# Query and key stacks split by head parity over two partition ranges, and the score matmuls of a step taken from opposite ranges

### What is the reference?

```python
Q = (hidden_states @ Wq.T).reshape(b, t, h, d)
latent_k = hidden_states @ Wk_down.T
q_lat = jnp.einsum('bthd,hdl->bthl', Q, q_to_latent)
logits = jnp.einsum('bthl,bsl->bhts', q_lat, latent_k) / math.sqrt(l)
logits = jnp.where(causal[None, None], logits, jnp.float32(-1e+30))
attn = jax.nn.softmax(logits, axis=-1)
ctx_lat = jnp.einsum('bhts,bsl->bhtl', attn, latent_v)
heads = jnp.einsum('bhtl,hld->bthd', ctx_lat, v_up)
x = _layernorm(x + heads.reshape(b, t, h * d) @ Wout.T)
# then x = _layernorm(x + experts(x)), the top 2 of 8 experts per row
```

### Which lines change?

Even heads now lie on partitions 0 to 50 and odd heads on 64 to 114, each with its own 48 part rows and three maximum rows, so a stack has 8 head slots along its free axis in place of 16 and the padding rows are gone. A unit's score matmuls use heads of one parity and its maximum matmuls heads of the other. Each stack load becomes six DMAs of half-length rows, and each maximum row two. `small` now runs ahead of the score unit. GpSimd clears the future blocks in five operations a quad, not six. The weights' columns are ordered by parity, and the three clears of a stack are one memset.

```diff
-MAX_ROW = 96
+MAX_ROW = 48
+HALF = 64
...
-        q_stack = [sb(f"q_stack{i}", [P, H, T], BF16) for i in range(STACK)]
-        k_stack = [sb(f"k_stack{i}", [P, H, T], BF16) for i in range(STACK)]
+        q_stack = [sb(f"q_stack{i}", [P, G, T], BF16) for i in range(STACK)]
+        k_stack = [sb(f"k_stack{i}", [P, G, T], BF16) for i in range(STACK)]
...
-        TRI = 6
+        TRI = 5
...
-        def clear_stacks(eng, i):
-
-            for stack in (q_stack[i], k_stack[i]):
-                eng.memset(stack[0:MAX_ROW].rearrange("p h t -> p (h t)").bitcast(FP32), 0.0).then_inc(s_zero[i], 1)
-            eng.wait_ge(s_zero[i], 2)
-            eng.memset(k_stack[i][MAX_ROW:P].rearrange("p h t -> p (h t)").bitcast(FP32), BF16_ONES).then_inc(s_zero[i], 1)
-            eng.wait_ge(s_zero[i], 3)
+        def ones_in_stack(eng, i):
+
+            eng.memset(k_stack[i][:].rearrange("p g t -> p (g t)").bitcast(FP32), BF16_ONES).then_inc(s_zero[i], 1)
...
-                sp.wait_ge(s_zero[b.buf], 3)
+                sp.wait_ge(s_zero[b.buf], 1)
                 wait(sp, s_sc, exps(b.plus(-STACK), QUADS - 1, EB - 1))
-                for first, part, n in rows:
-                    dst = stack[first * D:(first + n) * D].rearrange("p h t -> p (h t)")
-                    if w == 0:
-                        src = parts[part:part + 1].rearrange("o d h t -> o d (h t)").broadcast_to([n, D, H * T])
-                    else:
-                        src = parts[part:part + n].rearrange("o d h t -> (o d) (h t)")
-                    sp.dma_start(dst, src).then_inc(s_stk[b.buf], 16)
+                for e in range(2):
+                    for first, part, n in rows:
+                        at = HALF * e + first * D
+                        dst = stack[at:at + n * D].rearrange("p g t -> p (g t)")
+                        if w == 0:
+                            src = parts[part:part + 1, :, G * e:G * (e + 1)].rearrange("o d g t -> o d (g t)")\
+                                .broadcast_to([n, D, G * T])
+                        else:
+                            src = parts[part:part + n, :, G * e:G * (e + 1)].rearrange("o d g t -> o d (g t)")
+                        sp.dma_start(dst, src).then_inc(s_stk[b.buf], 16)
 
...
-                        sp.dma_start(q_stack[nxt.buf][MAX_ROW + p:MAX_ROW + p + 1].rearrange("o h (i t) -> o (h i) t", i=TT),
-                                     max_parts[:, p, :]).then_inc(s_nmd[nxt.buf], 16)
+                        for e in range(2):
+                            at = HALF * e + MAX_ROW + p
+                            sp.dma_start(q_stack[nxt.buf][at:at + 1].rearrange("o g (i t) -> o (g i) t", i=TT),
+                                         max_parts[G * TT * e:G * TT * (e + 1), p, :]).then_inc(s_nmd[nxt.buf], 16)
...
-                bank, kk, pr = score[:, k % 2], k % 5, k // 5
+                bank, e, v = score[:, k % 2], k % 2, k // 2
+                lo = HALF * e
                 ks, qs = k_stack[b.buf], q_stack[b.buf]
                 R = MAX_ROW + PARTS
 
-                def mm(c0, j, h, start):
-                    return pe.matmul(bank[:, c0:c0 + T - P * j], ks[0:R, h, P * j:P * j + P], qs[0:R, h, P * j:T],
-                                     start=start, stop=True, skip_group_check=True)
-                h0 = QUAD * g + 2 * pr
-                if kk < 2:
-                    last = mm(0, 0, h0 + kk, True)
-                elif kk < 4:
-                    mm(0, 3, h0 + kk - 2, True)
-                    last = mm(P, 1, h0 + kk - 2, False)
+                def mm(c0, j, pr, start):
+                    return pe.matmul(bank[:, c0:c0 + T - P * j], ks[lo:lo + R, HP * g + pr, P * j:P * j + P],
+                                     qs[lo:lo + R, HP * g + pr, P * j:T], start=start, stop=True, skip_group_check=True)
+                if v == 4:
+                    mm(0, 2, 0, True)
+                    last = mm(2 * P, 2, 1, False)
+                elif v % 2:
+                    mm(0, 3, v // 2, True)
+                    last = mm(P, 1, v // 2, False)
                 else:
-                    mm(0, 2, h0, True)
-                    last = mm(2 * P, 2, h0 + 1, False)
+                    last = mm(0, 0, v // 2, True)
                 last.then_inc(s_sc, 1)
 
             def max_bank(b, g, k):
 
                 n = maxes(b, g, k // 2)
                 if k == 0 and g == 0:
-                    pe.wait_ge(s_stk[b.buf], 6 * 16 * (b.round + 1))
+                    pe.wait_ge(s_stk[b.buf], 12 * 16 * (b.round + 1))
...
-                bank, kk, pr = maxs[:, (g * MB + k // 2) % 2, k % 2], k % 5, k // 5
+                e, v = 1 - k % 2, k // 2
+                lo = HALF * e
+                bank = maxs[:, (g * MB + v) % 2, e]
                 ks, qs = k_stack[b.buf], q_stack[b.buf]
 
-                def mm(c0, i, h, start):
-                    pe.matmul(bank[:, c0:c0 + P * (i + 1)], qs[0:MAX_ROW, h, P * i:P * i + P],
-                              ks[0:MAX_ROW, h, 0:P * (i + 1)], start=start, stop=False, skip_group_check=True)
+                def mm(c0, i, pr, start):
+                    pe.matmul(bank[:, c0:c0 + P * (i + 1)], qs[lo:lo + MAX_ROW, HP * g + pr, P * i:P * i + P],
+                              ks[lo:lo + MAX_ROW, HP * g + pr, 0:P * (i + 1)], start=start, stop=False,
+                              skip_group_check=True)
 
                 def mask(cols, n):
                     return pe.matmul(cols, ident_bf[:], ahead[:, 0:n], start=False, stop=True, skip_group_check=True)
-                h0 = QUAD * g + 2 * pr
-                if kk < 2:
-                    mm(0, 3, h0 + kk, True)
-                    last = mask(bank[:, 3 * P:4 * P], 1)
-                elif kk < 4:
-                    mm(0, 2, h0 + kk - 2, True)
-                    mm(3 * P, 0, h0 + kk - 2, False)
+                if v == 4:
+                    mm(0, 1, 0, True)
+                    mm(2 * P, 1, 1, False)
+                    last = mask(bank.rearrange("p (r t) -> p r t", r=2)[:, :, P:2 * P], 2)
+                elif v % 2:
+                    mm(0, 2, v // 2, True)
+                    mm(3 * P, 0, v // 2, False)
                     last = mask(bank[:, 2 * P:4 * P], 2)
                 else:
-                    mm(0, 1, h0, True)
-                    mm(2 * P, 1, h0 + 1, False)
-                    last = mask(bank.rearrange("p (e t) -> p e t", e=2)[:, :, P:2 * P], 2)
+                    mm(0, 3, v // 2, True)
+                    last = mask(bank[:, 3 * P:4 * P], 1)
                 if k % 2:
                     last.then_inc(s_msc, 1)
...
                     for k in range(EB):
+                        small(b, g, k)
                         if b.exists:
                             score_unit(b, g, k)
-                        small(b, g, k)
                         if mb.exists:
```

More of the change, by code:

```diff
@@ L80, in build @@
     HP = QUAD // 2
+    G = H // 2
     EB = 10
@@ L155, in build @@
         qk_rest = [sb("q_rest", [P, T]), sb("k_rest", [P, T])]
-        q_stack = [sb(f"q_stack{i}", [P, H, T], BF16) for i in range(STACK)]
-        k_stack = [sb(f"k_stack{i}", [P, H, T], BF16) for i in range(STACK)]
+        q_stack = [sb(f"q_stack{i}", [P, G, T], BF16) for i in range(STACK)]
+        k_stack = [sb(f"k_stack{i}", [P, G, T], BF16) for i in range(STACK)]
         v_aug = sb("v_aug", [P, STACK, TT * H * 2 * D + CT - 2 * D])
-        part_max = sb("part_max", [P, QUADS * HP, 5, 4])
+        part_max = sb("part_max", [P, 3, 2, G * 4])
         row_max = sb("row_max", [P, H, TT])
@@ L441, in _ @@
             pool.memset(padding[:, E + 1:E + 2], NOWHERE).then_inc(s_const, 1)
-            clear_stacks(pool, 0)
+            ones_in_stack(pool, 0)
             def step(b):
@@ L446, in step, with clear_future @@
                 if isinstance(b.num, int) and 0 < far.num < STACK:
-                    clear_stacks(pool, far.num)
-                def clear_future(g, pr):
+                    ones_in_stack(pool, far.num)
+                def clear_future(g, v):
                     pt = probs[:, g % 2]
[L452 to L464, removed]
+                    units = pt[:, 2 * v:2 * v + 2]
+                    if v == 4:
+                        blocks = units.rearrange("p u (r t) -> p u r t", r=2)[:, :, :, 0:P]
+                        pattern = [[0, 2], [0, 2], [1, P]]
+                    elif v % 2:
+                        blocks = units[:, :, 0:2 * P].rearrange("p u (i t) -> p u i t", i=2)
+                        pattern = [[0, 2], [0, 2], [1, P]]
+                    else:
+                        blocks, pattern = units[:, :, 0:P], [[0, 2], [1, P]]
+                    if b.exists:
+                        wait_apart(pool, s_exp, exps(b, g, 2 * v + 1), s_passed_pool)
+                        pool.affine_select(out=blocks, in_=blocks, compare_op=ALU.is_ge, fill=0.0, base=0,
+                                           pattern=pattern, channel_multiplier=-1).then_inc(s_tri, 1)
```

(68 more changed lines are left out.)

### Where does the old version spend its time?

How to read it: one execution, slowest core, us unless ns; L and a number is a source line. 1 busy time by engine, 2 the same in 40 slices (tenths; PEclk the granted TensorE clock), 3 DMA queues, 4 the chain that set the end, 5 groups by cost and what they waited for, 6 DMA issues and landing times. The chain is left out here.

```text
span 1333.3 us, 24578 instructions
## 1 busy us (share of the span) xinstructions
PE 951.2 (71%) x6815; PEld 500.0 (38%) x6816; DVE 728.1 (55%) x1753; ACT 600.3 (45%) x1355; POOL 565.2 (42%) x757
## 2 busy tenths in 40 slices
PE   2438669669696866969678696798733999999910
PEld 1214325234252433424233352343221666656600
DVE  2456437557575565757557485575224455554554
ACT  1106436355363534635355363555601555555536
POOL 7023123335253442525344263455532555555561
PEclk9969779889797878979898797899956999999955
DMA  3133142323433333342333423232226522222286
GB/s 76 39 61 65 32 90 71 91 77 75 90 76 81 87 77 81 71 97 70 81 94 76 90 77 89 81 67 53 55 75 191 140 75 74 75 74 68 70 207 174
DMA packets 125030, 113.23 MB, mean 85 GB/s; under 512 B 21755, under 2 KB 112381, under 8 KB 123408
## 3 DMA queue, kind: packets, MB, share of 16 engines
q1 hardware_dynamic: 116496, 95.15, 30.8%
q0 software_dynamic: 8448, 16.93, 3.8%
HBM read 67.51 MB, written 44.25 MB: 84 GB/s over the span
## 5 line engine op out<-in xcount | busy, mean ns | idle before, releaser
L697 ACT ACTIVATE probs<-score 128x512 f32<-128x512 f32 x640 | 367.0, 599 | 426.3 <-PE score L526 425.5
L829 DVE TENSOR_REDUCE part_max<-maxs 128x8 f32<-128x1024 f32 x320 | 388.3, 1220 | 212.6 <-PE maxs L554 211.2
L550 PE MATMUL maxs<-k_stack,q_stack 96*128 96x512 bf16 (+3 forms) x1024 | 259.3, 317 | 212.9 <-DVE part_max L829 146.5
L460 POOL TENSOR_SCALAR_AFFINE_SELECT probs<-probs 128x256 f32<-128x256 f32 (+1 forms) x384 | 183.3, 487 | 492.5 <-ACT probs L697 490.6
L526 PE MATMUL score<-q_stack,k_stack 99*128 99x512 bf16 (+3 forms) x1024 | 254.3, 311 | 22.0 <-DMA q_stack<-max_parts 12.3
L590 PE MATMUL attn<-probs,v_aug 128*32 128x512 f32 (+3 forms) x2048 | 212.9, 491 | 9.9 <-POOL probs L460 7.5
L550 PEld LDWEIGHTS maxs<-k_stack,q_stack 96*128 96x128 bf16 x1024 | 99.8, 102 | 261.0 <-DVE part_max L829 167.9
L1088 POOL DMA_INDIRECT expert_results<-res,res_to x136 | 133.6, 982 | 124.7 <-DVE res_to L1217 86.0
L554 PE MATMUL maxs<-ahead,ident_bf 128*128 128x256 bf16 (+1 forms) x640 | 168.8, 264 | 0.0
L526 PEld LDWEIGHTS score<-q_stack,k_stack 99*128 99x128 bf16 x1024 | 85.9, 99 | 213.1 <-ACT probs L697 101.2
L478 POOL DMA_INDIRECT expert_rows<-image,row_i x128 | 127.2, 994 | 43.3 <-issue 27.9
(11 more groups left out here) (151 smaller groups left out, 994.3 us busy)
## 6 DMA issues: line engine op xcount, KB each, us to landing
rows<-expert_rows SPq DMA_DIRECT2D x136, 65.0 KB
ya<-expert_results SPq DMA_DIRECT2D x32, 256.0 KB, 5.0
parts_q<-q_parts SPq DMA_DIRECT2D x48, 128.0 KB, 2.4
parts_k<-k_parts SPq DMA_DIRECT2D x48, 128.0 KB, 3.1
q_stack<-parts_q SPq DMA_DIRECT2D x16, 384.0 KB
k_stack<-parts_k SPq DMA_DIRECT2D x16, 384.0 KB
heads<-heads_out SPq DMA_DIRECT2D x64, 72.0 KB
x_in<-_attn_hidden_states_dram SPq DMA_DIRECT2D x16, 256.0 KB, 3.2
```

The costliest lines, as they stand in the source:

```text
L460: pool.affine_select(out=blocks, in_=blocks, compare_op=ALU.is_ge, fill=0.0, base=0, pattern=pattern, channel_multiplier=-1).then_inc(s_tr ...
L550: pe.matmul(bank[:, c0:c0 + P * (i + 1)], qs[0:MAX_ROW, h, P * i:P * i + P], ks[0:MAX_ROW, h, 0:P * (i + 1)], start=start, stop=False, ski ...
L697: act.activation(probs[:, g % 2, k, :], score[:, k % 2], ACT.Exp).then_inc(s_exp, 1)
L829: dve.tensor_reduce(flat[:, first:first + 8], maxs[:, (g * MB + m) % 2].rearrange("p c (i t) -> p (c i) t", t=P), AX.X, ALU.max)\
```

### How fast was the old version?

| what | value |
|---|---|
| median of 3 executions | 1340.12 us (1338.07 to 1344.56) |
| span of the profiled execution | 1333.3 us |
| its own time | not listed apart from the three, 1344.56, 1338.07 and 1340.12 us |
| TensorE matmul busy | 951.2 us, 71% |
| VectorE busy | 728.1 us, 55% |
| ScalarE busy | 600.3 us, 45% |
| GpSimd busy | 565.2 us, 42% |
| hardware DMA queue | 95.15 MB, 30.8% of 16 engines |

### What did the forecast say?

The prediction took TensorE to bound the running stretches, with a DMA-bound stall once a batch. From 1340 us it took 53 us for overlap and added 5 us for issues: 1292 us, range 1215 to 1355.

### Did it help?

Run time went up by 1.6%.

The changed kernel took 1366.76 us (median of 4 executions, 1354.39 to 1376.60), the kernel before 1340.86 us beside it. It is slower by 25.9 us between the medians; the ratio is 1.0162, 95% interval 1.0112 to 1.0211. Ratios with an interval leave out slow runs, here the one of 1376.60 us, while medians have all runs. The forecast was 1292 us. The profiled execution took 1366.79 us for a span of 1364.9 us.

A forecast was written before the change was run, and what follows sets the result against it.

The forecast's parts named there:

- TensorE bounds the running stretches: Attention's running stretches: TensorE busy for all 5.00 us of one, ScalarE 4.38, VectorE 3.88; each batch also has a stall.
- Score and maximum product run side by side on two ranges of rows: In each unit, row ranges should overlap as `attend`'s column ranges do; the pair cost one step each of 0.22 us.
- Each unit (score, maximum and mask product) sheds up to 0.22 us of TensorE: 40 units a batch, half counted, about 0.8 of that: 3.5 us a batch, 53 us over 15 batches.
- The doubled issues cost 5 us: Stack loads: six issues for three, 2.25 us more, mostly hidden; charged 0.3 us a batch, 5 us.
- The strongest counter-case: No overlap, or saving lost in a DMA chain lengthened 2.25 us in 15 batches: about 1374 us; slower given 0.18.
- Small work (projections, norm and routing) ahead of the scores costs little: In the units, `small` ahead of the scores costs little where TensorE is the limit; no size given.

### Why was the prediction wrong?

The cause of the slowdown is the removal of the zero rows. In the kernel before, each score product contracted over 99 rows and each maximum product over 96, about half of them zeros; the change cut them to 51 and 48. No matmul gets shorter by that (one of 512 columns shows 0.38 us with 99 rows and 0.39 us with 51), but TensorE's granted clock spends more time at 0.50 (1.2 of 2.4 GHz). From 300 to 700 us it was 0.79 on average where it had been 0.87, and in one batch TensorE was busy for every microsecond of three 4-us stretches behind the stall at 0.50. With 13 rows that add nothing put into each half (61 and 64 rows; zeros in the q stack), and all else of the change kept, the clock was 0.86 and the time 0.9989 of the kernel before (0.9954 to 1.0024), where the change itself stood at 1.0162. With the zero rows taken out of the kernel before, and nothing else, the clock fell to 0.59 and the time rose to 1677.6 us, 1.2568 of it.

The forecast was 1292 us and missed by 75 us. Some 48 us were forecast as a gain that the change doesn't bring even at the old clock (the kernel with the rows put back stands 0.7 us below the kernel before), and 23 to 27 us are the clock. Why lower row counts lower the clock isn't shown; that they do is.

Point by point:

- *TensorE bounds the running stretches.* Right, and it is why a lower clock reaches the end: in the changed kernel's three stretches of 4 us at a clock of 0.50 TensorE was busy for all 4.00 us, and no other engine for more than 3.20.
- *Score and maximum product run side by side on two ranges of rows.* Right as a mechanism: they start 0.01 us apart instead of 0.22 us. With both drawn from the same half instead, so that they ran one after another at 48 and 51 rows, the kernel took 1549 to 1622 us at a clock of 0.66 in place of 1367 us at 0.79, so the overlap gave back most of what the missing rows cost. That it does so because two products put more rows to work at a time fits these numbers and was not tested by itself.
- *Each unit (score, maximum and mask product) sheds up to 0.22 us of TensorE, and 0.8 of it counts in half of the units, 53 us in all.* This step failed. A 512-column unit went from 0.50 to 0.48 us between mask products at full clock: the mask product, which uses all 128 rows, now starts 0.32 us after the pair instead of 0.22 us after the maximum product, and the next unit 0.16 us after the mask instead of 0.06 us. A unit that follows `attend`, the product of probabilities and values, sheds 0.12 us (score to mask 0.33 us instead of 0.45), as it has no mask ahead of it. With four such units in ten the forecast's own reckoning gives some 14 us (an estimate: 0.06 us a unit on average, 20 units, 0.8 of it, 15 batches), not 53. The evidence of the forecast was `attend`, whose four overlapping products all use one division of the array, whereas here nearly every unit changes between two halves and the whole. The weights of the mask product, loaded before as the maximum product began, are now loaded 0.31 us after it began. The Trainium skill, TensorEngine Tiling (Array Packing), Key Properties, says it: "Changing tiling mode (not just tile) drains the TensorE". The trace agrees with that rule: 0.10 us more on either side of the mask, and in the kernel before 0.15 us from a mask to the column ranges of `attend` against 0.06 us to a full product. But no run left the mask out, so that the drain is all of it isn't shown.
- *Nothing was said of the clock.* This step is missing from the sum: the lost rows were put at nothing, though the profile before already had the clock at 0.50 in the stall. It was worth 23 to 27 us and turned the sign: the changed kernel stood 25.9 us above the kernel before (ratio 1.0162), the one with the rows put back 0.7 us below (0.9989).
- *The doubled issues cost 5 us.* No such cost shows. The issue of q's stack grew from 2.25 to 3.95 us, but the wait on `numer`, the load of the heads' results behind it, ended earlier: 15.65 us after the first issue in place of 16.17 (medians of thirteen batches). The strongest counter-case, in which longer issues lengthen this chain, is not what happened; that its 1374 us lies near the result is luck.
- *Small work (projections, norm and routing) ahead of the scores costs little.* Right: with the old order put back the changed kernel got slower, 1.0386 of the kernel before instead of 1.0162.

Two runs filled the stall with repeated score products, to hold the clock. In the kernel before the clock rose from 0.87 to 0.94 and the time by 1.1%; in the changed kernel it only reached 0.81, as the filling ended before the stall did, and the time stood at 1.0277 of the kernel before. So a higher clock is no gain in itself where work is added for it.

The Trainium skill, TensorE: Matmul & The Clock Gate, Part 1, ties the clock to "how busy the PE has been recently". In the unpadded kernel before, four stretches of 5 us in a row were each busy for 5.00 us by the profile and stayed at 0.50. Here the measurement decides: busy time as the profile counts it was not enough for the upper level, and what moved the clock between otherwise equal kernels was the number of rows in the contraction (0.59 with 48 and 51, 0.87 with 96 and 99).

### What carries over to other kernels?

Before zero rows are trimmed off a contraction, look at the granted clock: they cost no TensorE time of their own, and here they kept it at the upper level for most of the time (1330 us with 96 and 99 rows, 1678 us with 48 and 51). When two products are to share the array by rows, measure from one unit to the next, with whatever full-array product stands between them; the starts of the pair alone promise too much. And a busy share near 100% at a clock of 0.50 is a reason to ask what the array works on, not a sign that it is at its limit.

### What did the runs show of the hardware?

- Rows that add nothing count for the granted clock: 0.59 with 48 and 51 rows one product at a time, 0.87 with 48 more that are zeros in q and k; 0.79 with 48 and 51 rows in two halves side by side, 0.86 with 13 more in each half that are zeros in q and ones in k.
- Two products on different halves of the rows start within 0.01 us of each other, with different output banks, but a full-array product behind them starts at 0.32 us, not 0.22 us, and the next pair behind that at 0.16 us, not 0.06 us.
- With the q stack loaded as six transfers of half-length rows, with the same bytes, `numer` behind it took a median of 10.9 us from issue to landing, before 12.6 us. But it was also issued later, 4.76 us after the first of the q loads instead of 3.57 us in the batches shown, so the net gain is the 0.5 us above.
